# The rest of an adjacency tile in one VectorE operation of 2048 columns

### What is the reference?

```python
x = x + gnn0(layernorm(x), adj)    # adj @ n, and sum_j adj[i,j]*adj[j,i], then a weight
x = x + moe0(layernorm(x))         # 8 experts, the top 2 of a softmax
x = x + gnn1(layernorm(x), adj)    # d * (adj + I) * d @ (n @ w) + bias, d = rsqrt(row sums)
x = x + moe1(layernorm(x))         # 8 experts of 256, relu, top 2
```

### What was edited?

In both passes VectorE waits for both halves of `hi` and makes the rest of the whole tile in one operation over two neighbouring buffers; it then raises the semaphore `lo_done` (`lo3_done`) by two. What the other engines wait for is unchanged.

```diff
                 def split(u):
-                    for h in range(2):
-                        unit = 2 * u.n + h
-                        v.wait_ge(hi_done, unit + 1)
-                        nc.vector.tensor_tensor(lo[:, unit % HS, :], slot(u.tile_b)[:, h * HALF:(h + 1) * HALF],
-                                                hi[:, unit % HS, :].bitcast(F32), ALU.subtract).then_inc(lo_done, 1)
+                    both = slice(2 * u.n % HS, 2 * u.n % HS + 2)
+                    v.wait_ge(hi_done, 2 * u.n + 2)
+                    nc.vector.tensor_tensor(lo[:, both, :], slot(u.tile_b).rearrange("p (h n) -> p h n", h=2),
+                                            hi[:, both, :].bitcast(F32), ALU.subtract).then_inc(lo_done, 2)
...
                 def split(p, t):
-                    for h in range(2):
-                        v.wait_ge(hi3_done, p * 32 + (2 * t + h + 1))
-                        slot = (2 * t + h) % 4
-                        nc.vector.tensor_tensor(lo3[:, slot, :], raw3[:, t % RING3, h * HALF:(h + 1) * HALF],
-                                                hi3[:, slot, :].bitcast(F32), ALU.subtract).then_inc(lo3_done, 1)
+                    both = slice(2 * t % 4, 2 * t % 4 + 2)
+                    v.wait_ge(hi3_done, p * 32 + (2 * t + 2))
+                    nc.vector.tensor_tensor(lo3[:, both, :], raw3[:, t % RING3, :].rearrange("p (h n) -> p h n", h=2),
+                                            hi3[:, both, :].bitcast(F32), ALU.subtract).then_inc(lo3_done, 2)
```

### What does the profiler show before the change?

How to read it: one execution, slowest core, us unless ns; L and a number is a source line. 1 busy time by engine, 2 the same in 40 slices (tenths; PEclk the granted TensorE clock), 3 DMA queues, 4 the chain that set the end, 5 groups by cost and what they waited for, 6 DMA issues and landing times. The chain is left out here.

```text
span 2631.1 us, 36574 instructions
## 1 busy us (share of the span) xinstructions
PE 2435.8 (93%) x10845; PEld 1840.3 (70%) x10845; DVE 2369.9 (90%) x4684; ACT 1353.0 (51%) x1746; POOL 903.8 (34%) x559
## 2 busy tenths in 40 slices
PE   2999999999999999659994799999999999999998
PEld 2666766766676777557763677777777778777775
DVE  7888989999898998978889899999999999999997
ACT  3333433433333442138884666656666666666653
POOL 1999799797878775310005100000000000000000
PEclk9999999999999999659997899999999999999999
DMA  6888888888888783126552797777777777777751
GB/s 231 334 333 333 313 334 335 304 335 302 333 308 333 292 307 132 42 57 162 160 155 90 292 349 273 271 270 257 267 286 273 263 262 281 272 267 284 270 210 61
DMA packets 208757, 673.23 MB, mean 256 GB/s; under 512 B 15377, under 2 KB 118881, under 8 KB 137953
## 3 DMA queue, kind: packets, MB, share of 16 engines
q1 hardware_dynamic: 204482, 669.90, 70.6%
q10 hardware_dynamic: 4128, 1.61, 0.3%
HBM read 662.51 MB, written 8.95 MB: 255 GB/s over the span
## 5 line engine op out<-in xcount | busy, mean ns | idle before, releaser
L548 POOL TENSOR_TENSOR accP<-accP,prod 128x512 f32<-128x512 f32 x450 | 763.9, 1698 | 72.2 <-DVE e_rows L575 12.3
L1338 ACT ACTIVATE hi<-raw 128x1024 fp32r<-128x1024 f32 x512 | 538.4, 1059 | 322.8 <-PE bank L1545 312.4
L1386 DVE TENSOR_TENSOR lo<-raw,hi 128x1024 fp32r<-128x1024 f32 x512 | 607.7, 1218 | 64.7 <-ACT hi L1338 54.6
L484 ACT ACTIVATE hi<-raw 128x1024 fp32r<-128x1024 f32 x272 | 287.6, 1060 | 549.0 <-PE bank L648 534.7
L583 DVE TENSOR_TENSOR lo<-raw,hi 128x1024 fp32r<-128x1024 f32 x272 | 510.8, 1917 | 0.2 <-ACT hi L484 0.2
L654 PE MATMUL bank<-raw,g 128*128 128x512 f32 x960 | 433.1, 594 | 0.0
L575 DVE CUSTOM_DVE_ANT_0 prod<-bank,raw 128x512 f32<-128x512 f32 x544 | 343.5, 684 | 90.3 <-PE bank L618 84.7
L1543 PE MATMUL bank<-hi,gH 128*128 128x512 f32 x1024 | 401.0, 392 | 11.1 <-DVE lo L1386 11.0
L1544 PE MATMUL bank<-lo,gH 128*128 128x512 f32 x1024 | 399.7, 390 | 0.0
L1545 PE MATMUL bank<-hi,gL 128*128 128x512 f32 x1024 | 399.6, 390 | 0.0
L654 PEld LDWEIGHTS bank<-raw,g 128*128 128x128 f32 x960 | 177.0, 191 | 176.1 <-issue 173.0
(11 more groups left out here) (210 smaller groups left out, 3437.8 us busy)
## 6 DMA issues: line engine op xcount, KB each, us to landing
raw<-adj_tiles SPq DMA_DIRECT2D x512, 1024.0 KB, 5.3
cb<-c_dram SPq DMA_DIRECT2D x256, 256.0 KB, 5.5
raw<-adj_rows SPq DMA_DIRECT2D x40, 1024.0 KB, 7.0
bt<-x SPq DMA_DIRECT2D x16, 256.0 KB, 2.8
xb_dram<-xn SPq DMA_DIRECT2D x16, 256.0 KB, 2.3
nb<-xb_dram SPq DMA_DIRECT2D x16, 256.0 KB, 5.3
out<-oT SPq DMA_DIRECT2D x16, 256.0 KB, 2.5
stage<-w ACTq DMA_DIRECT2D x2, 512.0 KB, 15.8
```

The source lines that it names most:

```text
L484: nc.scalar.activation(hi[:, unit % HS, :], slot(u.tile_b)[:, h * HALF:(h + 1) * HALF], ACT.Copy).then_inc(hi_done, 1)
L548: nc.gpsimd.tensor_tensor(acc, old, prod[:, u.n % 2, m * W:(m + 1) * W], ALU.add).then_inc(acc_step, 1)
L1338: nc.scalar.activation(hi3[:, (2 * t + h) % 4, :], raw3[:, t % RING3, h * HALF:(h + 1) * HALF], ACT.Copy).then_inc(hi3_done, 1)
L1386: nc.vector.tensor_tensor(lo3[:, slot, :], raw3[:, t % RING3, h * HALF:(h + 1) * HALF], hi3[:, slot, :].bitcast(F32), ALU.subtract).then_i ...
```

### How long did it take before?

| | before |
|---|---|
| median of 3 runs | 2630.0 us (2628.25 to 2635.35) |
| profiled execution | 2632.9 us, span 2631.1 us |
| mean granted clock of TensorE | 0.968 of full speed |
| busy in the span: TensorE, VectorE, ScalarE, GpSimd | 93%, 90%, 51%, 34% |
| chain that ended last | TensorE 29%, VectorE 11% of the span |
| waits of VectorE's `lo` for ScalarE's `hi`, second pass | 54.6 us, 58 times |
| waits of TensorE's matmul on `hH` for VectorE's `hL`, second pass | 22.1 us |

### What did the forecast say?

TensorE was taken to bound pass 1, with TensorE and VectorE close in pass 2. Panels 0 and 1 (14) + lost lead (15) - saving (10) = 19, less unused lead: 15 us slower, 2645 us, 8 in 10 between 2628 and 2660.

### Faster or slower?

The edit cost 2.0% of the run time.

The changed kernel takes 2684.5 us (2681.8 to 2686.7, 4 runs) against 2629.2 us (2628.3 to 2635.4, 4 runs) of the kernel before: 1.0205 times as long, with a 95% interval of 1.0185 to 1.0225. It is 55 us slower; 15 us were forecast, in a range that ended at 2660 us.

What follows compares the result with a forecast made beforehand.

Steps and rivals of the forecast that it cites:

- The operation's length, 2.29 us, and a saving of 0.07 us a tile: Pass 2, VectorE: one 2048-column operation takes 2.29 us against 2.35 for the pair; 18 us less work, some 10 us counting.
- The loop of panel 0: Pass 2, panel 0: release, copy, rest, hand-overs and TensorE's tile take 6.4 us for two tiles, was 5.44; 8 us lost.
- Panel 1, 6 us: Pass 2, panel 1, which has no expert work either: the same longer loop over two tiles loses some 6 us.
- The later panels, about 15 us of lost lead less 10 us of saving: Pass 2, 14 or so panels: VectorE's lead falls 1.1 us before each gate arithmetic, about 15 us; saving some 10 us.
- Pass 1, no change because TensorE bounds it: Pass 1: TensorE, busy 899.10 of 900.00 us, has other work between rests, so a whole rest comes in time; no change.

### Why was the prediction wrong?

The direction was right and the size was not: 55 us were lost, not 15. The main cause is that VectorE, with one operation per tile, starts a tile's rest only when ScalarE has made both halves of `hi`, in a loop that has buffers for two tiles. With that wait alone (two operations, handed over one by one) the kernel took 2665.9 us, 34 us of the 55. Point by point:

- **The operation's length, 2.29 us, and a saving of 0.07 us a tile: right in size, wrong in worth.** It took 2290 ns and VectorE's rests of pass 2 fell from 607.7 to 586.1 us, 0.08 us a tile. The prediction let some 10 us of that come off the time. With two operations that wait for both halves and are handed over together, as in the change, pass 2 took 1145.4 us, with the one operation 1141.5: at most 3.9 us.

- **The loop of panel 0 (6.4 us for two tiles instead of 5.44, 8 us in all): right.** Two tiles took 6.62 us, and the panel 54.7 us where it had taken 47.1. It needs both parts of the change: with the wait for `hi` alone the panel took 47.1 us, with the joint handing over alone 48.3.

- **Panel 1, 6 us: about right for the loop, but a term was left out.** It lost 9.6 us (50.7 to 60.3). With ScalarE's copy of the gate weights moved behind `hi`, the panel took 56.8 us, so that copy, which the sum did not have, accounts for 3.5 us: TensorE waits 1.85 us for the rest behind the copy (to 1578.82 us in the changed kernel's trace), and right after this wait its clock stood at half (1.2 GHz) for 3.4 us, 1.7 us of work. The 6.1 us that stay are what was forecast.

- **The later panels, about 15 us of lost lead less 10 us of saving: the mechanism was right, and the term is the main miss.** A later panel went from 71.8 to 73.7 us, 1.9 us over 14 panels, 26 us where the sum had 5. The lead of VectorE over TensorE (how long before its use a rest or an expert operation is done) was taken to be lost once in a panel, 1.1 us before the gate's arithmetic. It is lost twice, and the second place stood in the sum at nothing. TensorE's weight load waits for the expert operation that VectorE has queued behind the rest, and this wait grew by 0.95 us in step 4 of a panel, after the first part of the gate's arithmetic (13 us over 14 panels, near the 15 forecast), and by 0.94 us in step 12 (another 13 us). In step 12 ScalarE waits for the gate weights and copies them before it makes the next `hi`; these are the two rows of the changed kernel's timeline, and VectorE's rest behind them:

```profile
1865.54 0.59 ACT L1353 ACTIVATE ct<-bank 8x512 f32<-8x512 f32 x1 [2.94 <-PE bank L1603]
1866.03 1.99 ACT L1337 ACTIVATE hi<-raw 128x1024 fp32r<-128x1024 f32 x2
...
1868.12 2.29 DVE L1384 TENSOR_TENSOR lo<-raw,hi 128x2048 fp32r<-128x2048 f32 x1 [1.62 <-ACT hi L1337]
```

  A rest of 1024 columns could begin after the first half of `hi`, about 1.0 us sooner. With the copy moved behind `hi` in the changed kernel the wait was gone, a panel took 72.6 us and the whole 2666.3 us, 18 us less; the same move in the kernel before changed nothing (2631.8 against 2630.1 us).

- **Pass 1, no change because TensorE bounds it: wrong.** The long operation in pass 1 alone took 2641.6 us against 2631.9, so it costs 9.7 us there, where the prediction put nothing. The prediction asked only whether a whole rest would come in time and left out GpSimd, whose additions run beside VectorE's rests. Beside the long rest an addition took up to 3.43 us instead of at most 2.36, and VectorE's products waited for additions 53.0 us where they had waited 5.0. At the end of the first group of tiles (the last tile before TensorE forms its column sums) the delay reached TensorE, as this stretch of the changed kernel shows (VectorE, then TensorE):

```profile
276.94 0.69 DVE L575 CUSTOM_DVE_ANT_0 prod<-bank,raw 128x512 f32<-128x512 f32 x1 [1.17 <-POOL accP L548]
...
280.59 2.75 DVE L582 TENSOR_TENSOR lo<-raw,hi 128x2048 fp32r<-128x2048 f32 x1
...
283.49 0.47 PE L644 MATMUL bank<-hi,iwH 128*128 128x512 f32 x1 [2.84 <-DVE lo L582]
```

  The products wait for an addition, the rest is queued behind them, and TensorE stands still for 2.84 us. From 100 to 1000 us TensorE's matmuls waited 8.2 us for VectorE where they had waited 0.4. With two short operations and otherwise the same waits and handing over they still waited 3.1 us, and with the joint handing over alone as much. So about 5 us go with the length of the operation and about 3 with the coarser handing over, about half a microsecond at the last tile of each group. With the two short operations pass 1 ended at 1024.5 us instead of 1036.7, but that difference is not the operation's alone: TensorE's clock was full in that trace and stood at half for 13.6 us in the changed kernel's and as long in that of the kernel before, which is 6.8 us of work. That the 5 us come from GpSimd's additions is argued from these rows; it was not tried without GpSimd's work.

Together: 7.6 (panel 0), 9.6 (panel 1), 26 (later panels) and 9.7 us (pass 1) make 53 of the 55 us.

### What carries over to other kernels?

Merging two operations saves a fixed cost once, but it makes the merged one wait for the last of its inputs and hand over its first output late; where a ring holds only two such units, lay that loop out (release, copy, operation, use) for every stage, and count in each stage how often the follower has caught up with its supplier, because the lost lead is paid each time. An engine that runs at 90% busy with other work queued behind the merged operation loses more by the late start than the saved issue cost: here 0.08 us a tile was saved, and a panel of 16 tiles nevertheless took 1.9 us longer. Where another engine contends with the operation, look at that engine's longest instructions, not its mean. And before the ends of a stretch in two traces are compared, look at the granted clock in both: here it hid 3 us of waits.

### What did the runs show of the hardware?

VectorE's rest and GpSimd's addition hold each other up by whole instructions in pass 1. In the changed kernel the additions that overlap no rest take 1.26 to 1.31 us, and the shortest rest of 2048 columns 2.28 us; together an addition took up to 3.43 us and a rest up to 3.40 us, each about one instruction of the other longer. The Trainium skill, page "SBUF — State Buffer", section "SBUF: two separate sides", says that a VectorE operation with two inputs in SBUF and a GpSimd operation that reads SBUF take a shared pair of ports as an exclusive lock, for a whole instruction. The trace agrees, by the 2.15 us that the longest addition took more than the median one. For VectorE the merging was a large gain there, 2.71 us a tile in the mean where the pair had taken 2 x 1.92 us; it went into waits, since TensorE bounds the pass.
